# Two-layer graph network: layer 1's last group in tile steps, the last chunk's MLP in halves, the result in six other pieces on two queues

## The edit

Batch 23, the last, holds groups 50 and 51; group 50 now has two pulled tiles instead of one, and so six gathered tiles instead of seven. Group 51's eight tiles are taken in four steps (tiles 0 to 3, the pulled tile 7, tiles 4 and 5, tile 6), each with an add, a relu and its scatter matmuls of its own, and tiles 4 to 6 signal on semaphores of their own. Chunk 5 is aggregated in two halves: blocks 22 and 23 ahead of group 51's messages, with their MLP products placed between its scatter matmuls, and block 24 after them. Chunk 4's last product and its two evictions are placed in between as well. The scale and shift of the normalisation take one dependent step less on VectorE. The result goes in pieces of 2, 5, 5, 5, 5 and 3 blocks (before 5, 5, 5, 4, 3 and 3), and the two partition spans of each piece are stored on two queues, SyncE's and ScalarE's. A check is added that selects the general branch when group 51's first destination lies below block 24 (not taken for this input). The diff, without declarations and that check:

```diff
--- before.py
+++ after.py
@@ -49,7 +49,7 @@
 EARLY_BANKS = ((1, 3), (3, 5), (5, 7))
 PAIR_TILES = TILES_PER_GROUP // 2
 N_BATCHES = (N_GROUPS - EARLY) // 2
-BATCH_PULLED = tuple((1, 1) if batch % 4 == 3 else (2, 1) for batch in range(N_BATCHES))
+BATCH_PULLED = tuple((1, 1) if batch % 4 == 3 and batch < N_BATCHES - 1 else (2, 1) for batch in range(N_BATCHES))
 BATCH_EDGES = 3 * TILE
 N_SETS = EARLY + N_BATCHES
 EDGE_SLOTS = 2
...
@@ -119,6 +119,16 @@
 DVE_BLOCKS = 1
 EPS = 1e-5
 
+
+LAST_GROUP = N_GROUPS - 1
+LAST_STEPS = (range(0, 4), range(7, 8), range(4, 6), range(6, 7))
+LAST_HALF_MM_BANKS = (3, 4)
+LAST_HALF_NODES = (BLOCKS - 1) * PARTS
+assert BATCH_PULLED[-1][1] == 1
+
+RESULT_BOUNDS = (0, 2, 7, 12, 17, 22, BLOCKS)
+RESULTS = [range(b0, b1) for b0, b1 in zip(RESULT_BOUNDS, RESULT_BOUNDS[1:])]
+
 assert N_GROUPS == SLOTS * ROUNDS and BLOCKS * PARTS == N_NODES and LAST_TILE == N_TILES - 1
 assert max(len(blocks) for blocks in CHUNKS) * ROW <= BANK
 
...
@@ -346,6 +357,9 @@
         def node_ps(bank, c, width):
             bank = psum[0:PARTS, bank, :]
             return bank[:, 0:len(CHUNKS[c]) * width].rearrange("p (b f) -> p b f", f=width)
+
+        def result_ps(i):
+            return psum[0:PARTS, RESULT_BANK + i, 0:len(RESULTS[i]) * FEAT].rearrange("p (b f) -> p b f", f=FEAT)
 
         def half_columns(c, half):
             blocks = half_blocks(c, half)
...
@@ -451,6 +466,13 @@
         b1_col, b2_col, gamma_col, beta_col = (vectors[:, i:i + 1] for i in range(4))
         N_WEIGHTS = 12
 
+        def write_results(engine, span):
+            for i, blocks in enumerate(RESULTS):
+                here = slice(blocks.start, blocks.stop)
+                engine.wait_ge(out_ready, i + 1)
+                engine.dma_start(node_major(out)[span[0]:span[1], here], x_mid[span[0]:span[1], here]
+                                 ).then_inc(out_written, 16)
+
         block = ctx.enter_context(nc.Block())
 
         @block.sync
...
@@ -495,14 +517,11 @@
 
                 sp.wait_ge(edge_terms, 2 * (group - EDGE_SLOTS + 1))
                 load_edges(group)
-            for c in range(N_CHUNKS):
-                sp.wait_ge(out_ready, c + 1)
-                for p0, p1 in PART_SPANS:
-                    sp.dma_start(node_major(out)[p0:p1, chunk_blocks(c)],
-                                 x_mid[p0:p1, chunk_blocks(c)]).then_inc(out_written, 16)
+            write_results(sp, PART_SPANS[0])
             sp.wait_ge(early_written, 16 + 32 * EARLY_CHUNKS)
-            for written in (*table_written, out_written):
+            for written in table_written:
                 sp.wait_ge(written, 32 * N_CHUNKS)
+            sp.wait_ge(out_written, 32 * len(RESULTS))
 
         @block.gpsimd
         def _(pool):
...
@@ -629,10 +651,13 @@
                         tile = group * TILES_PER_GROUP + j
                         index, table = ((early_idx, early_table) if group < EARLY
                                         else (src_idx, tables[1]))
+                        landed = gathered[1][slot]
+                        if group == LAST_GROUP and j >= LAST_STEPS[2].start:
+                            landed = last_gathered[int(j in LAST_STEPS[3])]
                         nc.gpsimd.indirect_dma_start(
                             out=rows[:, slot, j, 0:FEAT], out_offset=None, in_=table,
                             in_offset=bass.IndirectOffsetOnAxis(ap=index[:, tile:tile + 1], axis=0),
-                        ).then_inc(gathered[1][slot], 16)
+                        ).then_inc(landed, 16)
 
         @block.vector
         def _(dve):
...
@@ -984,6 +1009,37 @@
                 dve.wait_ge(scattered[1], group + 1)
                 add_window(1, start, window_ps[group % 2])
 
+            def last_group():
+
+                group, last = LAST_GROUP, N_CHUNKS - 1
+                slot = ring_slot(group)
+                first, pulled, more, alone = LAST_STEPS
+                start = group_start(group)
+
+                def add_terms(tiles):
+                    here = slice(tiles.start, tiles.stop)
+                    half, j = divmod(tiles.start, HALF_GROUP)
+                    nc.vector.tensor_tensor(message[:, here], rows[:, slot, here, 0:FEAT],
+                                            edge_ps[half][:, j:j + len(tiles)], ALU.add).then_inc(summed, 1)
+
+                add_aggregate(last, 0)
+                dve.wait_ge(gathered[1][slot], rows_gathered(group - RING) + 16 * len(first))
+                dve.wait_ge(edge_terms, 2 * group + 2)
+                add_terms(first)
+                nc.vector.tensor_reduce(message[:, pulled.start], psum[:, pulled_banks(group)[0], 0:3 * FEAT].rearrange(
+                    "p (i f) -> p f i", i=3), AX, ALU.add).then_inc(summed, 1)
+                add_hidden(last - 1, 0, MLP_BANK)
+                dve.wait_ge(last_gathered[0], 16 * len(more))
+                add_terms(more)
+                add_hidden(last - 1, 1, MLP_BANK)
+                add_hidden(last, 0, LAST_HALF_MM_BANKS[1])
+                dve.wait_ge(last_gathered[1], 16 * len(alone))
+                add_terms(alone)
+                dve.wait_ge(scattered[1], group + 1)
+                add_window(1, start, window_ps[group % 2])
+                add_aggregate(last, 1)
+                add_hidden(last, 1, LAST_MM2_BANKS[0])
+
             def scatter_passes(layer, r, k):
                 group = r * SLOTS + k
                 group_tiles = bass.ds(group * TILES_PER_GROUP, TILES_PER_GROUP)
...
@@ -1029,11 +1085,15 @@
                 update_features(c)
                 finish_features(c, general)
 
-            def add_aggregate(c):
+            def aggregate_parts(c):
+
+                return [half_columns(c, half) for half in range(2)] if c == N_CHUNKS - 1 else [chunk_nodes(c)]
+
+            def add_aggregate(c, part=0):
 
                 chained(nc.vector.drain())
                 dve.wait_ge(hT_copied[1], 2 * (c + 1))
-                here = chunk_nodes(c)
+                here = aggregate_parts(c)[part]
                 nc.vector.tensor_tensor(hT[:, here], hT[:, here], sums[1][0:FEAT, here],
                                         ALU.add).then_inc(hT_summed, 1)
 
...
@@ -1086,12 +1147,9 @@
                         split_h1(i, N_CHUNKS - 1)
                     onehots_of(1, range(EARLY_BLOCKS, BLOCKS))
                 else:
-                    for group in range(N_GROUPS):
+                    for group in range(LAST_GROUP):
                         message_group(group)
-                    add_aggregate(N_CHUNKS - 1)
-                    add_hidden(N_CHUNKS - 2, 1, MLP_BANK)
-                    for half in range(2):
-                        add_hidden(N_CHUNKS - 1, half, LAST_MM2_BANKS[half])
+                    last_group()
 
             for layer in range(2):
                 before = steps[0]
...
@@ -1107,13 +1165,14 @@
             nc.vector.bn_aggr(bn[:], bn_parts[:].rearrange("f c s -> f (c s)")).then_inc(bn_var, 1)
             dve.wait_ge(bn_std, 1)
             chained(nc.vector.reciprocal(bn_scale[:], bn_scale[:]))
+            nc.vector.scalar_tensor_tensor(bn_minus[:], bn_scale[:], -1.0, gamma_col, ALU.mult, ALU.mult)
             chained(nc.vector.tensor_tensor(bn_scale[:], bn_scale[:], gamma_col, ALU.mult))
-            chained(nc.vector.tensor_tensor(bn_shift[:], bn[:, 0:1], bn_scale[:], ALU.mult))
-            nc.vector.tensor_tensor(bn_shift[:], beta_col, bn_shift[:], ALU.subtract).then_inc(bn_ready, 1)
-            for c in range(N_CHUNKS):
-                dve.wait_ge(result_done, c + 1)
-                nc.vector.tensor_tensor(x_mid[:, chunk_blocks(c)], x_mid[:, chunk_blocks(c)],
-                                        node_ps(RESULT_BANK + c, c, FEAT), ALU.add).then_inc(out_ready, 1)
+            nc.vector.scalar_tensor_tensor(bn_shift[:], bn[:, 0:1], bn_minus[:], beta_col, ALU.mult, ALU.add
+                                           ).then_inc(bn_ready, 1)
+            for i, blocks in enumerate(RESULTS):
+                here = slice(blocks.start, blocks.stop)
+                dve.wait_ge(result_done, i + 1)
+                nc.vector.tensor_tensor(x_mid[:, here], x_mid[:, here], result_ps(i), ALU.add).then_inc(out_ready, 1)
 
         @block.scalar
         def _(act):
...
@@ -1328,8 +1387,13 @@
                     part = mlp_part(group)
                     if part and part[1] < 2:
                         hidden_half(*part, MLP_BANK)
-                for half in range(2):
-                    hidden_half(N_CHUNKS - 1, half, LAST_MM1_BANKS[half])
+                for i, tiles in enumerate(LAST_STEPS):
+                    here = slice(tiles.start, tiles.stop)
+                    if i == 2:
+                        hidden_half(N_CHUNKS - 1, 0, LAST_HALF_MM_BANKS[0])
+                    act.wait_ge(summed, sums_made(LAST_GROUP - 1) + i + 1)
+                    nc.scalar.activation(message[:, here], message[:, here], ACT.Relu).then_inc(message_ready, 1)
```

(58 more changed lines are left out.)

## What the kernel has to compute

```python
h = maximum(layernorm(x), 0)                      # layer 0
x = x + (segment_sum(h[src], dst) / deg) @ W.T + h @ B.T
h = maximum(layernorm(x), 0)                      # layer 1
msg = relu(h[src] + edge_attr @ We + be)
h = h + segment_sum(msg, dst)
h = relu(h @ W1 + b1) @ W2 + b2                   # the MLP
mean, var = h.mean(axis=0), h.var(axis=0)         # over all nodes
x = x + relu((h - mean) * rsqrt(var + 1e-5) * gamma + beta)
```

## Baseline

| | |
|---|---|
| median of 3 runs | 695.2 us |
| profiled execution, its own time | 695.79 us |
| its span | 694.0 us |
| busy share: PE / DVE / ACT / POOL | 84% / 65% / 52% / 71% |
| granted TensorE clock, 640 to 650 us / 666 to 672 us / from 672 us on (share of full) | 1.00 / 0.92 / 0.50 |
| PE busy, 640 to 650 us / 666 to 672 us | 10.00 of 10 us / 1.90 of 6 us |
| last add of the result ends (VectorE) | 690.44 us |
| last store is issued (its issue ends) | 692.13 us |

### Profiler output for the unedited kernel

How to read it: one execution, slowest core, us unless ns; L and a number is a source line. 1 busy time by engine, 2 the same in 40 slices (tenths; PEclk the granted TensorE clock), 3 DMA queues, 4 the chain that set the end, 5 groups by cost and what they waited for, 6 DMA issues and landing times.

```text
span 694.0 us, 13992 instructions
## 1 busy us (share of the span) xinstructions
PE 585.3 (84%) x4979; PEld 488.0 (70%) x4979; DVE 453.8 (65%) x1495; ACT 361.5 (52%) x630; POOL 490.8 (71%) x512
## 2 busy tenths in 40 slices
PE   1089879797879869899999999999898998889864
PEld 0069778686868747688778888887686886767754
DVE  6798788687787578865556675676555656555224
ACT  3566456383646511565656585475455555555213
POOL 9587777776462777767777777777777777777740
PEclk9999999999999979999899999999898999999975
DMA  6311131131222234222322323332232223222212
GB/s 158 96 35 39 40 69 40 39 69 39 51 50 77 41 70 99 56 62 65 79 72 63 70 70 85 70 72 68 64 68 66 65 67 67 66 63 67 57 28 69
DMA packets 41445, 44.93 MB, mean 65 GB/s; under 512 B 26374, under 2 KB 29630, under 8 KB 41370
## 3 DMA queue, kind: packets, MB, share of 16 engines
q0 software_dynamic: 15360, 23.62, 17.4%
q1 hardware_dynamic: 21677, 12.71, 7.1%
q10 hardware_dynamic: 4333, 7.62, 3.2%
HBM read 39.41 MB, written 4.51 MB: 63 GB/s over the span
## 4 chain that ended last, share of the span: by engine, by line
PE 28%; POOL 25%; issue 10%; DVE 5%; ACT 1%; DMA 1%; DVEq 1%; POOLq 0%; ACTq 0%
POOL rows L632 25%; PE psum L1471 11%; PE psum L1404 5%; PE psum L1424 4%; PE psum L1488 3%; PE psum L1445 1%; DVE shared L776 1%; PE psum L1456 1%; PE psum L1698 1%; PE psum L1628 1%; DVE shared L758 1%; DMA pulled_src<-pulled_sources 1%; DVEq L866 1%; DVE shared L854 1%; ACT pull_distance L1283 1%
## 5 line engine op out<-in xcount | busy, mean ns | idle before, releaser
L632 POOL DMA_INDIRECT rows<-feature_table,src_idx x318 | 310.3, 976 | 99.3 <-issue 95.2
L1471 PE MATMUL psum<-h_parts,shared 125*128 125x288 bf16 x1650 | 217.2, 292 | 1.3 <-DVE message L821 1.3
L1471 PEld LDWEIGHTS psum<-h_parts,shared 125*128 125x128 f16 x1650 | 164.8, 100 | 48.5 <-issue 4.4
L540 POOL DMA_INDIRECT rows<-feature_table,src_idx x130 | 128.3, 987 | 53.2 <-issue 42.6
L1268 ACT ACTIVATE message<-message 128x384 f32<-128x384 f32 x96 | 49.2, 520 | 126.2 <-DVE message L793 114.8
L1628 PE MATMUL psum<-h_parts_space,shared 125*121 125x291 bf16 x650 | 113.1, 302 | 0.0
L1180 ACT CAST shared<-psum 125x550 f16<-125x550 f32 x156 | 94.5, 626 | 31.3 <-PE psum L1615 26.3
L854 DVE TENSOR_SCALAR shared<-centred_src,constants_sb 125x384 f16<-125x384 f16 (+2 forms) x432 | 107.9, 325 | 2.9 <-PE psum L1471 2.0
L1283 ACT ACTIVATE pull_distance<-centred_src,constants_sb 125x384 f16<-125x384 f16 (+1 forms) x192 | 96.9, 575 | 23.5 <-DVE centred_src L836 20.4
L1615 PE MATMUL psum<-shared 128*128 128x275 f16 x286 | 64.4, 303 | 41.0 <-DVE shared L776 23.7
L793 DVE TENSOR_TENSOR message<-rows,psum 128x384 f32<-128x384 f32 x96 | 42.2, 481 | 79.9 <-DMA rows<-feature_table,src_idx 69.9
(11 more groups left out here) (125 smaller groups left out, 520.3 us busy)
## 6 DMA issues: line engine op xcount, KB each, us to landing
rows<-feature_table,src_idx POOLq DMA_INDIRECT x448, 2.5
edges<-edge_attr SPq DMA_DIRECT2D x104, 64.0 KB
pulled_src<-pulled_sources ACTq DMA_DIRECT2D x24, 187.5 KB
x_sb<-early_sources ACTq DMA_DIRECT2D x4, 500.0 KB
feature_table<-h SPq DMA_DIRECT2D x6, 210.0 KB
x_sb<-x SPq DMA_DIRECT2D x3, 210.0 KB
early_table<-h SPq DMA_DIRECT2D x3, 210.0 KB
out<-x_mid SPq DMA_DIRECT2D x3, 210.0 KB
```

The source lines that it names most:

```text
L540: nc.gpsimd.indirect_dma_start(out=rows[:, u % RING, j, 0:FEAT], out_offset=None, in_=tables[0], in_offset=bass.IndirectOffsetOnAxis(ap=sr ...
L632: nc.gpsimd.indirect_dma_start(out=rows[:, slot, j, 0:FEAT], out_offset=None, in_=table, in_offset=bass.IndirectOffsetOnAxis(ap=index[:, t ...
L1471: last = nc.tensor.matmul(psum[:, bank, 0:3 * FEAT], pull_onehot[set_of(group) % 2][:, b, tile * TILE:(tile + 1) * TILE], h1_parts[:, b].r ...
```

## Expected

It took the end as bound by the chain following the gathers: 4.7 us there and 1.25 from the gather (5.9), plus 0.1, 0.8 and 0.1 after the aggregation, made 6.9; 695.2 - 6.9 = 688.3 us, range 686.0 to 691.3.

## Timing with the edit

Faster: a run takes 0.8% less time than it did.

The changed kernel takes 689.58 us (median of 12 runs, 686.72 to 693.06) against 695.38 us before on the same chips (12 runs, 692.34 to 698.4). The ratio is 0.992, with a 95% interval of 0.9899 to 0.994, so the kernel is faster by 5.8 us by the medians. The profiled execution took 690.38 us with a span of 688.5 us (before 695.79 and 694.0), which is 5.5 us.

What follows compares the result with a forecast made beforehand.

Steps and rivals of the forecast that it cites:

- group 51's tiles and chunk 5's MLP no longer stand in one row behind the last gather: End of layer 1, last gather's landing to statistics' aggregation: 5 us remain of 9.7, so 4.7 us gained.
- The forecast left 5 us between the last landing and the aggregation: End of layer 1: about 4 us of remaining work plus about 1 us before the last tile is taken up.
- One gather less moves the last one forward: Group 50, GpSimd's gathers: one gather fewer makes the last landing 1.25 us earlier, at 670.9.
- The 25 more pull matmuls hide: TensorE, group 50: 3.2 us of added matmuls fit into 2.2 us idle behind the pull and slack in groups 50 and 51.
- The strongest way to a slower kernel: Extra pull meets a full TensorE, delays groups 49 to 51 by 3.2 us, small VectorE steps queue; ends at 696 us.
- The last tile is taken up about 1 us after it lands: Group 51: VectorE evicts both earlier halves first and TensorE fits products between scatters, so the last tile waits about 1 us.
- four evictions into the row behind the last landing: Before the change, the 9.7 us from last landing to aggregation included four evictions with their statistics, one after another.
- Two queues save 0.8 us at the end: Result stage: last add ends at 690.44, last issue at 692.13 with two in series; two queues save about 0.8 us.
- The first, smaller piece brings 0.1 us: Result stage: transposes start 0.45 us earlier, but the second piece keeps them waiting, so 0.1 us stays.
- The shorter chain of the shift brings 0.1 us: Scale and shift of the normalisation, after the aggregation: the shorter shift chain gives 0.1 us.

## Looking back

### Why the prediction was right, and which of its steps were not

The forecast was 688.3 us, 6.9 us less than before; measured were 689.58 us, 5.8 us less. It expected 5.9 us to be won up to the aggregation of the statistics and 1.0 us after it. The profiles show 5.92 us and -0.12 us. So the larger sum held, in part by luck, and the smaller one came to nothing.

- **The main cause is that group 51's tiles and chunk 5's MLP no longer stand in one row behind the last gather.** This step was right. With the last group and the MLP taken as before, and everything else as changed, the kernel took 694.27 us against 695.12 us before (ratio 0.9989, 0.9969 to 1.0009), where the full change has 0.992 (0.9899 to 0.994). From the issue of the last gather to the aggregation of the statistics it took 12.17 us before, 12.13 us with the last group undone, and 7.43 us after. The forecast of this term was 4.7 us; the profiles give 12.17 - 7.43 = 4.74 us.
- **That size, however, belongs to executions in which TensorE's clock stays full, and that it was met is luck in part.** The forecast left 5 us between the last landing and the aggregation, from durations at half clock (an eighth of the 2.86 us scatter and so on), and hadn't asked when the clock falls. Before the change, TensorE sat idle for 5.43 us ahead of the last scatter and did it at half clock. The profiled changed kernel needed 4.9 us (7.43 less the landing's 2.5), but with its clock full for most of it. With the same instructions up to VectorE's last add, a run with all stores on one queue had the granted clock at 0.50 from 1 us after the last gather's issue on, and took 9.25 us to the aggregation, 6.8 us from the landing: 12.17 - 9.25 = 2.9 us won, not 4.7. At the clock that the forecast had reckoned with, its 5 us were too few, mostly in the wait of the last tile (2.0 us, forecast 1). The profiled run of the changed kernel and one that stored only the last piece kept the full clock up to 5 us or more behind that issue and took 7.43 and 7.27 us. The median's gain of 5.8 us may contain both kinds, in shares that aren't known.
- **One gather less moves the last one forward.** It was forecast at 1.25 us; the last gather came 1.18 us earlier (14.97 - 13.79 us from group 49's first add), and with one pulled tile in group 50 again it came 1.17 us later. The aggregation came 2.9 us later in that second run: the other 1.75 us lie behind the last gather, where its clock fell 1 us after the issue, and whether the pulled tile had a part in that isn't shown. In the chain after the change, though, it is group 50's last gather that holds group 51 up, not the last gather of all: the same amount, by another way.
- **The 25 more pull matmuls hide.** Right: the pull took 6.29 us instead of 3.23, and the idle 2.22 us of TensorE ahead of the next edge products were gone. The strongest way to a slower kernel, that this pull delays three groups, didn't come about. The forecast missed a side effect here: in both profiles with one pulled tile in group 50 the clock fell to half behind that idle time, and in none of the six with two. What this is worth in the total isn't shown.
- **The last tile is taken up about 1 us after it lands, because VectorE works in order.** The wait was there with 0.67 us in the profiled run. With the add put ahead of the eviction of chunk 5's first half it began at the landing. At the early half clock it waited 2.0 us (4.49 us after the issue, less 2.49). The forecast had also put four evictions into the row behind the last landing before the change; only chunk 5's two, from 680.29 us on, stood in it, while chunk 4's two (at 673.37 and 677.20) ran beside TensorE's work.
- **Two queues save 0.8 us at the end: this step failed.** It took the last issue, which ended 1.7 us after the last add, for what the end waits for. The last issue did move to 0.5 us after the last add, and the end didn't: 3.56 us after the last add before, 3.68 us with two queues, 3.66 us with the new pieces on one queue. What sets the end is the data already queued: the DMA engines' share was 0.83 to 1.00 from the second piece on, and with only the last piece stored the end came 2.58 us after the last add, though the last issue ended as late after it (0.48 us). The Trainium skill says in "DMA: Bandwidth & Descriptors", section "Issuing engines are not separate DMA queues", that transfers started by different engines run on the same 16 DMA engines and that starting them from several engines only saves issue time. The traces agree: 3.66 us with one queue, 3.68 us with two.
- **The first, smaller piece brings 0.1 us.** The forecast saw rightly that the transposes would start earlier and then wait. From the start of the scaling to VectorE's last add it took 7.02 us before (690.44 - 683.42) and 7.08 us after (684.82 - 677.74), so nothing was won. The early store only left the DMA engines idle between 681 and 682 us.
- **The shorter chain of the shift brings 0.1 us.** From the start of the aggregation to the start of the scaling it took 1.60 us before (683.42 - 681.82) and 1.54 us after (677.74 - 676.20): 0.06 us.

Still open: how the 4.7 us split between the four steps and the two halves. Without the halves the kernel took 692.3 us (ratio 0.9956, 0.9939 to 0.9973), but its clock fell early in the profile; the aggregation came 2.5 us later than in the profiled changed kernel and 0.8 us later than in the run with all stores on one queue, whose clock had fallen at nearly the same place. Not shown is also what makes the clock fall early in one execution and late in another.

### What to carry to other kernels

Look at what stands behind the last item of a stream: what needs only the earlier items (their adds, their products, their half of the next stage) can be done while the last one is under way, and here that was worth 4.7 of the 5.9 us where TensorE's clock stayed full and about 2.9 us, an estimate from one run of the same tail, where it fell early, against 1.2 us for making the stream shorter. Before stores are spread over more queues, read the DMA share of the stretch: where it was near 1 here, a second queue moved nothing, while fewer data did (1.1 us with only the last piece stored). Whether data that start earlier without a gap would help wasn't tried. And compare two executions stage by stage only after the granted clock of each has been read.

### What the runs showed of the hardware

- TensorE's clock at the end of a kernel isn't the same from run to run. With the same instructions it fell from full to half 1 us after the last gather's issue in one run, about 5 us after it in a second, and about 7 us after it in a third; TensorE had been busy for 3.62 of 5 us, 5.60 of 9 us and 5.31 of 10 us before. What decides between them isn't shown. The stretch behind the gather took 9.25, 7.43 and 7.27 us. The Trainium skill says in "TensorE: Matmul & The Clock Gate", section "What's actually happening", that a monitor sets the array's clock by how busy it has recently been, to 1.2 or 2.4 GHz; the granted clock's two levels here, 0.50 and 1.00, agree with that.
- With TensorE's idle time filled by useful pull matmuls, its clock stayed full where it had fallen before. Ahead of the change the granted clock was 0.87 in the mean between 650 and 660 us, with 7.78 us busy; after it, it was 1.00 with 10.00 us busy, and the scatter of group 49 took 1.58 us instead of 2.62 us. It isn't chance alone: with one pulled tile put back, TensorE was busy for 8.06 of the 10 us, the clock fell again, and that scatter took 2.84 us, while all five further kernels with two pulled tiles kept 1.00 there.
- With the DMA engines' share at 0.83 to 1.00, the stores of the result moved 192 to 244 GB/s, and the end of the program came about 1 us after the last data (before the change the share is 0.00 from 693.0 us on, with the end at 694.0).
